# A token's number in its slot's row: scattered expert results, and sort turns at other steps

**Trace summary.** One profiled execution on the slowest core, in us unless ns is written; L12 is line 12 of the kernel. 1 busy time (PEld: TensorE's weight loads), 2 busy tenths in 40 slices (PEclk: granted clock), 3 DMA queues, 4 the chain that ended last, 5 costly groups with the idle time before them and its releaser, 6 DMA issues. The chain is left out here.

```text
span 3613.3 us, 31359 instructions
## 1 busy us (share of the span) xinstructions
PE 1665.9 (46%) x8755; PEld 1265.7 (35%) x8801; DVE 2343.4 (65%) x4579; ACT 1070.4 (30%) x2064; POOL 1844.0 (51%) x1790
## 2 busy tenths in 40 slices
PE   0888572026678721037867313333333444333333
PEld 0777571014456520026757212122222222222222
DVE  7899969908777799957651235555555555555555
ACT  0766462243334310015546111211122222111122
POOL 5100003850001034736774577777777777777771
PEclk9988755568889855569975556666666666666666
DMA  5960000111112000111000422222222222222221
GB/s 217 367 238 0 3 11 15 35 43 45 49 56 66 29 26 24 37 55 35 26 26 15 45 39 42 37 32 42 42 42 42 40 42 42 42 32 37 42 42 34
DMA packets 260345, 192.94 MB, mean 53 GB/s; under 512 B 189749, under 2 KB 207322, under 8 KB 259504
## 3 DMA queue, kind: packets, MB, share of 16 engines
q0 software_dynamic: 62336, 80.53, 10.3%
q1 hardware_dynamic: 192608, 101.59, 10.0%
q10 hardware_dynamic: 5328, 9.97, 0.7%
HBM read 97.30 MB, written 96.57 MB: 54 GB/s over the span
## 5 line engine op out<-in xcount | busy, mean ns | idle before, releaser
L1335 POOL DMA_INDIRECT edge_rows<-node_table,edge_ids x1024 | 1055.8, 1031 | 331.4 <-issue 296.2
L1455 PE MATMUL x_b_featT<-ident,x_feat 128*128 128x128 f32 x128 | 34.8, 427 | 941.5 <-PEq L1074 941.5
L1455 PEld LDWEIGHTS x_b_featT<-ident,x_feat 128*128 128x128 f32 x128 | 22.9, 217 | 946.9 <-issue 946.9
L490 DVE TENSOR_TENSOR sort_ping<-sort_pong 128x1024 f32<-128x1024 f32 (+1 forms) x240 | 291.5, 1256 | 85.4 <-ACT sort_pong L886 82.0
L1210 DVE TENSOR_TENSOR win_score<-win,masked 128x384 f32<-128x384 f32 x32 | 18.1, 566 | 499.3 <-DMA win<-edge_table,win_ids 499.3
L992 POOL DMA_INDIRECT adjacent<-keys,row_ids x256 | 247.9, 968 | 152.9 <-issue 77.8
L96 ACT ACTIVATE arena<-x,shift,rstd 128x128 f32 (+1 forms) x640 | 262.2, 483 | 210.9 <-DMA slots<-arena,send 164.8
L1461 PE MATMUL x_b_hid<-x_featT,x_w 128*128 128x512 f32 x512 | 308.1, 757 | 35.4 <-PEq L1074 35.4
L490 DVE TENSOR_TENSOR sort_pong<-sort_ping 128x1024 f32<-128x1024 f32 (+1 forms) x240 | 291.7, 1257 | 12.9 <-ACT sort_ping L886 8.4
L971 POOL DMA_DIRECT2D slot_results<-arena x40 | 21.7, 543 | 468.9 <-DVE arena L651 468.9
L967 POOL DMA_INDIRECT slots<-arena,send x128 | 161.3, 1260 | 179.0 <-issue 179.0
(11 more groups left out here) (334 smaller groups left out, 4432.1 us busy)
## 6 DMA issues: line engine op xcount, KB each, us to landing
edge_table<-zeros SPq DMA_DIRECT2D x8, 5120.0 KB
edge_rows<-node_table,edge_ids POOLq DMA_INDIRECT x1024
slots<-zeros SPq DMA_DIRECT2D x2, 5120.0 KB
arena<-slots SPq DMA_DIRECT2D x40, 256.0 KB, 2.6
slot_results<-arena POOLq DMA_DIRECT2D x40, 256.0 KB, 2.6
edge_table<-edge_rows SPq DMA_DIRECT2D x64, 160.0 KB, 4.5
out_dram<-x_y ACTq DMA_DIRECT2D x33, 256.0 KB
adjacent<-in_adj_dram SPq DMA_DIRECT2D x32, 256.0 KB, 2.6
```

The lines of the kernel that those rows point to most:

```text
L490: step(dve.tensor_tensor(vb[:, :, t, :], va[:, :, 0, :], va[:, :, 1, :], op))
L1335: pool.indirect_dma_start(rows[:, u, c, :], None, table_dram, bass.IndirectOffsetOnAxis(ids[:, u, c:c + 1], 0)).then_inc(rows_in[u], 16)
```

**Starting point.**

| what | before |
| --- | --- |
| median of 3 runs | 3620.01 (3619.5 to 3621.03) |
| the profiled execution, its own time | 3614.99 |
| its span | 3613.3 |
| PE busy | 1665.9 (46%) |
| DVE busy | 2343.4 (65%) |
| ACT busy | 1070.4 (30%) |
| Pool busy | 1844.0 (51%) |
| DMA, all queues | 260345 packets, 192.94 MB |

**Computes.**

```python
x = x + gnn0(norm(x), adj)                       # 128 graphs of 128 nodes = tokens, 128 features
t = norm(x).reshape(T, 128)                      # ffn0
idx = argmax(softmax(t @ gate_w + gate_b));  prb = its probability
pos = place of the token among those of its expert;  kept = pos < C      # C = 1.25 * T / 8, 8 experts
buf[idx, pos] = t                                # only kept tokens
y = relu(buf @ w1 + b1) @ w2 + b2                # per expert, 128 -> 512 -> 128
x = x + y[idx, min(pos, C - 1)] * (prb * kept)   # one row per token
x = x + gnn1(norm(x), adj)
x = x + ffn1(norm(x), edge_index)                # segment softmax over edges, then 4 experts
```

**Modification.** Each slot's row in `slots` grows from 128 to 129 words; the last holds a mark from which the token's number is worked out (an empty slot gives a number out of bounds). Beside the experts, Pool writes each step's results to `token_results` by four indirect DMAs, at the rows of their tokens; this table is cleared ahead. The gather behind the experts is gone: SyncE loads the results in token order by 32 direct DMAs. `combine` runs in the last sort level, in the ranking and behind it. The first level's turns are done in the midst of the scatter (behind groups 20 and 22), the second level's first turn ahead of expert step 0, and the turns of the later levels move by one level towards the front.

```diff
+SLOT = FEAT + 1
+NO_TOKEN = 2 * TOKENS
...
-        send, fetch, weight = sb("send", [P, GRAPHS], U32), sb("fetch", [P, GRAPHS], U32), sb("gate_weight", [P, GRAPHS])
+        send, weight = sb("send", [P, GRAPHS], U32), sb("gate_weight", [P, GRAPHS])
+        mark, mark_i = sb("mark", [P, GRAPHS]), sb("mark_i", [P, GRAPHS], I32)
+        token_of = sb("token_of", [P, 4, PER], U32)
...
-        rows = [view(lo, PER, FEAT) for lo in (0, 512, 7168, 7680)]
+        rows = [view(7168 + k * PER * SLOT, PER, SLOT) for k in range(4)]
...
-        rows_v = rows_dram.rearrange("(k p r) d -> k p r d", p=P, r=PER)
-
-        got = view(7168, 2, PER, FEAT)
+        tokens_v = rows_dram.rearrange("(b i) d -> i b d", i=NODES)
+        token_s, marked, unwritten = sem("x0_token"), sem("marked"), sem("unwritten")
+
+        got = view(0, 2, PER, FEAT)
...
-        THERE_AFTER = {1: 6, 2: 13, 3: 21, 4: 30, 5: STEPS - 1, 6: STEPS - 1}
-        BACK_AFTER = {1: 6, 2: 14, 3: 22, 4: 31, 5: STEPS - 1, 6: STEPS - 1}
+        THERE_AFTER = {1: -1, 2: 6, 3: 14, 4: 23, 5: 32, 6: STEPS - 1}
+        BACK_AFTER = {1: 0, 2: 7, 3: 15, 4: 24, 5: 34, 6: STEPS - 1}
+
+        FIRST_THERE, FIRST_BACK = 20, 22
         ROW_STEPS = 1 + 2 * ((LOG_COLS - 1) // 2) + 1
...
-                    dve.wait_ge(res_out[n % 2], 16 * (n // 2))
+                    dve.wait_ge(res_out[n % 2], 16 * PER * (n // 2))
                 dve.tensor_tensor(res[:, n % 2, :, :], b_res[:, n % 2, :, :],
                                   b2[:, h, :].unsqueeze(1).to_broadcast([P, PER, FEAT]), ALU.add).then_inc(res_s, 1)
 
             def combine(n):
-                dve.wait_ge(came[n % 2], 16 * PER * (n // 2 + 1))
+                dve.wait_ge(came[n % 2], 16 * (n // 2 + 1))
...
-                    if THERE_AFTER.get(level, 0) == STEPS - 1 and joined < GROUPS:
+                    if level == LEVELS - 1 and room < ROW_STEPS:
                         combine(joined)
                         joined += 1
...
-            while joined < GROUPS:
-                combine(joined)
-                joined += 1
             dve.sem_inc(sorted_s, 1)
...
-            dve.wait_ge(got_stats, GROUPS)
-            norms[2].dve_before_root(dve)
...
-            norms[2].dve_behind_root(dve)
...
                 dve.tensor_tensor(hot_graph[:, c % 2, :, :], span[:, P:3 * P].unsqueeze(1).to_broadcast([P, BATCH, 2 * P]),
                                   part[:, 1, cols].unsqueeze(2).to_broadcast([P, BATCH, 2 * P]), ALU.is_equal).then_inc(hot, 1)
+                combine(joined)
+                joined += 1
...
             dve.sem_inc(ranked_s, 1)
+            while joined < GROUPS:
+                combine(joined)
+                joined += 1
+            dve.wait_ge(got_stats, GROUPS)
+            norms[2].dve_before_root(dve)
+            norms[2].dve_behind_root(dve)
...
             clear(sp, slots_dram, slots_clear)
+            clear(sp, rows_dram, unwritten)
             clear(sp, edges_dram, cleared)
...
             for n in range(STEPS):
                 ge(sp, rows_turned, n - 3)
+                ge(sp, token_s, n - 3)
                 sp.dma_start(rows[n % 4], slots_v[n]).then_inc(rows_in[n % 4], 16)
-            sp.wait_ge(sorted_s, 1)
-            sp.dma_start(keys_dram.rearrange("(p b) f -> p (b f)", p=P), from_to["sorted"][0][:, :]).then_inc(keys_out, 16)
+            for s in res_out:
+                sp.wait_ge(s, 8 * PER * STEPS)
+            for n in range(GROUPS):
+                ge(sp, added, n - 1)
+                sp.dma_start(got[:, n % 2, :, :], tokens_v[:, n * PER:(n + 1) * PER, :]).then_inc(came[n % 2], 16)
+                if n == ROW_STEPS:
+                    sp.wait_ge(sorted_s, 1)
+                    sp.dma_start(keys_dram.rearrange("(p b) f -> p (b f)", p=P), from_to["sorted"][0][:, :]).then_inc(keys_out, 16)
...
             turn_rows(0)
             turn_rows(1)
             hidden(0)
+            turns(1, 0)
             for n in range(STEPS):
                 if n + 2 < STEPS:
                     turn_rows(n + 2)
...
             for n in range(GROUPS):
                 if n >= 2:
                     act.wait_ge(sent[n % 2], 16 * PER * (n // 2))
-                normalise(act, sent_feat[:, n % 2, :, :], x, rstd, shift, n).then_inc(sent_normed, 1)
-            turns(0, 0)
-            turns(0, 1)
+                if n == 0:
+                    act.wait_ge(marked, 1)
+                act.activation(sent_feat[:, n % 2, :, FEAT:SLOT], mark[:, n * PER:(n + 1) * PER].unsqueeze(2), ACT.Copy)
+                normalise(act, sent_feat[:, n % 2, :, 0:FEAT], x, rstd, shift, n).then_inc(sent_normed, 1)
+                if n == FIRST_THERE:
+                    turns(0, 0)
+                if n == FIRST_BACK:
+                    turns(0, 1)
 
             def copy_rows(m):
                 act.wait_ge(rows_turned, m + 1)
                 ge(act, hid_mm, (m - 1) * HC)
                 act.activation(rowsT[:, m % 2, :], b_rowsT[:, :, :].rearrange("p r i -> p (r i)"), ACT.Copy).then_inc(rowsT_s, 1)
+                if m >= 4:
+                    act.wait_ge(res_out[m % 2], 16 * PER * ((m - 4) // 2 + 1))
+                act.activation(token_of[:, m % 4, :].unsqueeze(2), rows[m % 4][:, :, FEAT:SLOT], ACT.Copy, bias=float(NO_TOKEN), scale=-1.0).then_inc(token_s, 1)
...
             copy_rows(0)
             grow(0)
+            turns(1, 0)
             for n in range(STEPS):
                 if n + 1 < STEPS:
                     copy_rows(n + 1)
...
-            norms[2].act_root(act)
             for h in (0, 1):
                 there_or_back(4 * LEVELS + h)
+            norms[2].act_root(act)
             act.wait_ge(norms[2].done, 1)
             act.wait_ge(ranked_s, 1)
             att1.act(act)
...
+            pool.iota(mark_i[:, :], [[-NODES, GRAPHS]], base=NO_TOKEN, channel_multiplier=-1).then_inc(ordered, 1)
...
+            pool.wait_ge(unwritten, clears(rows_dram) * 16)
             for n in range(STEPS):
                 pool.wait_ge(res_s, n + 1)
-                pool.dma_start(rows_v[n], res[:, n % 2, :, :]).then_inc(res_out[n % 2], 16)
+                pool.wait_ge(token_s, n + 1)
+                for r in range(PER):
+                    pool.indirect_dma_start(rows_dram, bass.IndirectOffsetOnAxis(token_of[:, n % 4, r:r + 1], 0), res[:, n % 2, r, :], None,
+                                            bounds_check=TOKENS - 1, oob_is_err=False).then_inc(res_out[n % 2], 16)
                 if (n + 1) % SLOT_GROUPS == 0 and n // SLOT_GROUPS + 2 < EXPERTS:
                     load(n // SLOT_GROUPS + 2)
-            for s in res_out:
-                pool.wait_ge(s, 8 * STEPS)
-            for n in range(GROUPS):
-                if n >= 2:
-                    pool.wait_ge(added, n - 1)
-                for v in range(PER):
-                    q = n * PER + v
-                    pool.indirect_dma_start(got[:, n % 2, v, :], None, rows_dram, bass.IndirectOffsetOnAxis(fetch[:, q:q + 1], 0)).then_inc(came[n % 2], 16)
-            pool.wait_ge(came[0], 16 * PER * GROUPS // 2)
-            pool.wait_ge(came[1], 16 * PER * GROUPS // 2)
             pool.iota(span_i[:, :], [[1, 3 * P]], base=0, channel_multiplier=0).then_inc(span_s, 1)
             pool.wait_ge(keys_out, 16)
             pool.wait_ge(ranked_s, 1)
...
-    slots_dram = nc.dram_tensor("slots", (EXPERTS * CAPACITY, FEAT), F32).ap()
-    rows_dram = nc.dram_tensor("slot_results", (EXPERTS * CAPACITY, FEAT), F32).ap()
+    slots_dram = nc.dram_tensor("slots", (EXPERTS * CAPACITY, SLOT), F32).ap()
+    rows_dram = nc.dram_tensor("token_results", (TOKENS, FEAT), F32).ap()
```

More of the change, by code:

```diff
@@ L408, in front @@
         route, exped, ranked, ordered, routed = (sem(f"route_{n}") for n in ("step", "exp", "ranked", "order", "done"))
-        sent_feat = view(8960, 2, PER, FEAT)
+        sent_feat = view(8952, 2, PER, SLOT)
         sent_normed, sent = sem("sent_normed"), (sem("sent_even"), sem("sent_odd"))
@@ L456, in clear @@
             flat = table.rearrange("(p r) d -> p (r d)", p=P)
+            width = math.gcd(flat.shape[1], CLEAR)
             for c in range(clears(table)):
-                part = flat[:, c * CLEAR * REPEAT:min((c + 1) * CLEAR * REPEAT, flat.shape[1])].rearrange("p (r w) -> p r w", w=CLEAR)
-                sp.dma_start(part, zeros[:, :].unsqueeze(1).to_broadcast(list(part.shape))).then_inc(done, 16)
+                part = flat[:, c * CLEAR * REPEAT:min((c + 1) * CLEAR * REPEAT, flat.shape[1])].rearrange("p (r w) -> p r w", w=width)
+                sp.dma_start(part, zeros[:, 0:width].unsqueeze(1).to_broadcast(list(part.shape))).then_inc(done, 16)
         @block.vector
@@ L610, in _ @@
             dve.wait_ge(gate_in, 32)
-            dve.wait_ge(ordered, 2)
+            dve.wait_ge(ordered, 3)
             link2(dve.tensor_copy(order[:, :, :], order_i[:, :, :]))
+            dve.tensor_copy(mark[:, :], mark_i[:, :]).then_inc(marked, 1)
             L = logits[:, :, :]
@@ L636, in _ @@
```

(3 more changed lines are left out.)

**Outcome.** Change in run time: -2.3%.

| what | before | after |
| --- | --- | --- |
| median | 3620.44 (8 runs) | 3538.46 (8 runs, 3535.37 to 3541.39) |
| the profiled execution's span | 3613.3 | 3535.8 |
| DVE busy | 2343.4 (65%) | 2344.0 (66%) |
| Pool busy | 1844.0 (51%) | 1888.8 (53%) |
| DMA | 260345 packets, 192.94 MB | 303915 packets, 197.57 MB |

The ratio is 0.9772, with a 95% interval from 0.9762 to 0.9783: 82 us less. The range of the prediction, 3528 to 3592, holds the time; its likeliest value, 3560, was 22 us too high. No engine's busy sum fell. What fell is the time in which DVE waited.

What follows compares the result with a forecast made beforehand. DVE was taken to set the pace from 580 to 1600 us, with some 227 us idle to be won. The second attention would start near 1545 instead of 1606, so 3620 - 60 = 3560 us, range 3528 to 3592.

Steps and rivals of the forecast that it cites:

- DVE sets the pace and the 74 us gap can be filled: From 580 to 1600 us DVE sets the pace; its 74 us wait for ACT's first turns shrinks to 10 to 15.
- The scatter ends 30 us later, and DVE then idles 35 us: Scatter slowed by busy DVE and ACT's turns, ending near 825; DVE then idle some 35 us until second level's turn.
- The expert stretch of 490 us: Expert stretch, 480 us before: six more transposed steps add 27, wider-spaced turns give back about 20; 490, ending near 1335.
- Behind the experts, 212 us forecast in three terms: After the experts: last level with 11 additions 120, ranking with 8 additions 55, last 13 additions and norm 37 us.
- The way to slower: Four indirect writes and ACT's wait cost each of 40 expert steps 2 us: 80 lost, 3640; chance of slower 0.06.

**Why the prediction was right, and where its sum was off.**

The change does two things: it does the sort's turns earlier (the first ones in the midst of the token scatter), and it writes the experts' results straight to token rows, beside the experts, so that no gather stands behind them.

**The main cause.** The second attention waits for DVE, which has 796 to 798 us of work from 580 us on in every version, and what the change takes away is DVE's idle time ahead of the attention: 229 us before, 150 us after, for a time 82 us shorter (ratio 0.9772). Its longest wait, 74 us for the first turns behind the whole scatter, is 16.5 us now, and the waits for the gather are gone. Each half was also run alone:

| kernel | time won, us | DVE idle from 580 to the attention | of it for turns and ahead of results | for gathers or loads |
| --- | --- | --- | --- | --- |
| before | 0 | 229 | 189 | 22 |
| token rows with late additions, turns as before | 23 | 209 | 192 | 0.5 |
| new turns alone | 28 | 203 | 127 | 57 |
| new turns, late additions, gather kept | 44 | 188 | 129 | 42 |
| the change, whole | 82 | 150 | 132 | 0.5 |
| the change, additions ahead of the ranking | 81 | 150 | 131 | 0.2 |

The turns take away some 60 us of waits for turns and results. With a gather behind the experts more than half of that is given back, as the gather cannot begin before the last result (1327 us) and then takes 208 us: DVE's wait for it grows from 22 to 57 us. The token rows take that wait away. Alone the two halves win 23 and 28 us, together 82: some 31 us exist only when both are there. Placing part of the additions, and the norm with them, behind the ranking is worth 16 us while there is a gather to hide (28 against 44 us won) and nothing without one (82 against 81).

**DVE sets the pace and the 74 us gap can be filled: right.** The forecast was that the first turns, done behind groups 20 and 22 of the scatter, shrink this wait to 10 or 15 us. It is 16.5 us now, and the turn back costs another 9.6. A whole level of row steps ran from 747 to 806 us, and DVE's idle time up to there fell from 108 to 30 us. The forecast named the 74 us alone. Behind them DVE had also waited 19.9 us for the experts' first result, and this wait went too. The row of that wait in the kernel before, then the three long waits of the changed kernel:

```profile
814.53 0.69 DVE L651 TENSOR_TENSOR arena<-banks,b 128x512 f32<-128x512 f32 x1 [19.94 <-PE banks L847]
```

```profile
732.23 2.36 DVE L499 TENSOR_TENSOR sort_ping<-sort_pong 128x1024 f32<-128x1024 f32 x2 [16.52 <-ACT sort_pong L906]
747.19 4.49 DVE L499 TENSOR_TENSOR sort_ping<-sort_pong 128x2048 f32<-128x2048 f32 x2 [9.57 <-ACT sort_pong L906]
825.95 2.36 DVE L499 TENSOR_TENSOR sort_ping<-sort_pong 128x1024 f32<-128x1024 f32 x2 [18.54 <-ACT sort_pong L906]
```

**The scatter ends 30 us later, and DVE then idles 35 us: mis-sized.** It ended 16 us later (810 against 794), and DVE idled 18.5 us (807 to 826), until the second level's turn. The forecast took Pool's pace from the 40 us (620 to 660) in which the sort did mostly its early steps and Pool had 20 scatters. Beside steps of the kind that fill the gap Pool was quicker, and the kernel before shows it in the next 40 us, with DVE as busy (39.3 us) and 26 on Pool:

```profile
660.00:700.00 40.00, 1.97 (x8) 1.57 (x8) 39.30 (x34) 9.89 (x24) 32.39 (x26) 0.50 0.12 41
```

In the filled gap (740 to 780) it was 25, and Pool waited for ACT for 2.6 us in all. The first result came at 837, where 845 was implied (490 us ahead of 1335).

**The expert stretch of 490 us: nearly right, by two errors that offset each other.** From the first result to the last it was 494 us, 482 before. The forecast added six transposed steps (27 us) and took off 20 us for more expert steps between a level's two turns. The stretch holds four more such steps, 18 instead of 14, worth 19 us, and DVE's idle time in it fell by 8 us only (97 to 88). No run separated what the wider spacing of the turns gave. With the four writes a step left out, the idle time was 86.

**Behind the experts, 212 us forecast in three terms: the step that missed most.** From the last result to the attention it took 197 us: the last level with 11 additions 117 (120 forecast), the ranking with 8 additions 50 (55), the last 13 additions and the norm 30 (37). The 13 additions with their statistics took 27 us, 2.1 each; the forecast doesn't say what it took them for. These three terms were 15 us too high together, the start of the experts 8 too late, the stretch 4 too short: 19 us, of which the forecast's rounding took back 2 (1335 and 212 make 1547, and it said 1545). So the attention started 17 us earlier than forecast, at 1528. The other 5 of the 22 us between 3560 and 3538 don't stand in this stretch: the medians differ by 82 us, the profiled executions by 77.5.

**The way to slower (four indirect writes a step and ACT's wait for them cost 2 us a step): did not come.** The 160 writes took 208 us of Pool's time, in which it otherwise waited for DVE; ACT waited 2.0 us for them in all. With direct writes and the gather put back, all else as changed, the stretch was 3 us shorter, less than 0.1 us a step.

**What the prediction did not say:** that the win of the early turns depends on the gather being gone. It summed the whole change and never priced the gather, so the sum could come out without it; it would not have told what either half is worth. For the turns alone I expected 12 us, and 28 were measured.

**What to carry to other kernels.**

When an in-order engine holds the path, add up its idle time by cause before and after, over one stretch that ends where the next stage starts: here some 797 us of work stayed put in six kernels, and the idle time explained what each won to within 3 us. Work that is moved forward is worth only as much as the next thing in line lets through; look for the transfer that starts at a fixed event (here the last result) before counting the gain, and move its issue into an engine's idle time beside the stage that makes its data. Where two orders give the engine the same work without new waits, as with the additions here, the order is free.

**What the runs showed of the hardware.**

DVE's sort steps slow Pool's indirect DMAs, and are hardly slowed by them. In the kernel before, with DVE idle, one of 128 rows took 0.97 us and 0.30 us passed until the next:

```profile
746.14 0.97 POOL L967 DMA_INDIRECT slots<-arena,send  x1 [0.30 <-issue]
747.42 0.97 POOL L967 DMA_INDIRECT slots<-arena,send  x1 [0.30 <-issue]
```

In the changed kernel DVE's sort runs at that time, and every second or third one takes 1.96 us (timeline of Pool):

```profile
754.11 0.97 POOL L997 DMA_INDIRECT slots<-arena,send  x1 [0.30 <-issue]
755.39 1.96 POOL L997 DMA_INDIRECT slots<-arena,send  x1 [0.30 <-issue]
757.66 0.97 POOL L997 DMA_INDIRECT slots<-arena,send  x1 [0.30 <-issue]
758.93 0.97 POOL L997 DMA_INDIRECT slots<-arena,send  x1 [0.30 <-issue]
```

The longest scatter of the kernel before, 3.63 us from 651.3 to 655.0, stood beside a TENSOR_SCALAR of 128x4096 of the sort and ended with it (654.8). DVE's own step hardly changes: in the changed kernel one of 128x1024 took 1224 ns on average where an indirect DMA ran at the same time, and 1221 where none did. The Trainium skill's page GPSIMD Engine Reference, section Key points, says that GpSimd's SBUF interfaces are shared with VectorE and contended by DVE instructions with two SBUF inputs. The trace agrees: the sort step is such an instruction, 104 of the 128 scatters overlapped one instead of 70, and the mean scatter rose from 1260 to 1373 ns.

The 32 direct loads in token order, issued by SyncE while DVE sorted, ranked and added, kept DVE waiting 0.5 us in all (median landing 2.8 us). The Trainium skill's page DMA: Bandwidth & Descriptors, section SWDGE vs HWDGE vs iDMA, says that DVE in its 2-port perf mode locks GpSimd out of the SBUF state into which it writes its descriptors, and that DMAs issued by the hardware path are immune to that. The short wait fits that but doesn't test it: no run here loads the same rows from both sides.

Clearing the token table ahead cost little (with the other new transfers there are 43,570 packets more): the routing ended at 591.5 us before and 592.1 after.
